# Window attention: o turned and projected ahead of P times V, scores late in the step

## The chip, the cores and the metric

One core of a Trainium2 chip runs one program. The metric is the device time of one execution in microseconds (us); the median of three runs of the kernel before is 3557.15 us (3555.45 to 3558.6).

## The reference, cut to what matters

The network has four layers on two images of 192 x 112 x 112: window attention with an MLP, a Sobel fusion, a ConvNeXt block with 7x7 taps, and a 13x13 depthwise convolution merged from seven branches. The change lies in the attention alone, which computes for each window of 8 x 8 pixels:

```
h = layernorm(x) * ln1_g + ln1_b
q, k, v = split(h @ qkv_w)                       # 8 heads of 24
attn = softmax(einsum('bnhd,bmhd->bhnm', q, k) * 24 ** -0.5)
o = einsum('bhnm,bmhd->bnhd', attn, v)
a = o @ proj_w + proj_b + x                      # goes on to the MLP
```

## The kernel before, in words

The two images make 196 blocks of 128 rows; a block is two windows of 64 pixels. `attention` (lines 289 to 667) writes one instruction stream for each engine, fully unrolled. `unrolled` (line 94) calls a body for steps t = 0, 1, 2, ..., and in a step each stage works on another block: `t.back(k)` is the block k steps behind. `LAG` is by how many steps the last stage trails. An engine runs its stream in the order written; between engines, only semaphores (`wait_ge`) order the work. All stages run in one software pipeline, in float32, except that the product with the QKV weights is made of high and low parts (float32r) in five matmuls.

A block goes through these stages, with the step in which each is done (AHEAD is 3):

- SP loads x of the block and, once in two blocks, the columns of x transposed (`xt`, lines 356 and 357; three buffers). From step 28 on it also issues one expansion of taps for the later convolutions in each step (line 385), 128 in all.
- VectorE takes the statistics (471, 476). For each pair of blocks POOL copies the columns to their high parts (413, 415) when QKV of an earlier pair is done, and forms 1/deviation (419, 424). VectorE forms the low parts in every second step (493, 494): high parts subtracted from the columns.
- t-3: TensorE multiplies h with the QKV weights in two halves (599, 605); VectorE scales the halves into rows of q and k (484, 487), ScalarE copies v (536); TensorE turns q and k (640), ScalarE copies them (542).
- t-4: scores (620) into PSUM banks 0 to 3; VectorE takes the maximum (499) and subtracts it ("shift", 503); ScalarE takes the exponential (546).
- t-5: TensorE turns P (648), ScalarE copies it (552).
- t-6: P times V (631); VectorE divides by the sums (509, 513), which gives o.
- t-7: TensorE turns o into a part of bank 2 (657), ScalarE copies it (558).
- t-8: projection into a part of bank 1 (665, 666). VectorE adds x (467) at t-9, at the head of its next step.

Because the scores, the turned o and the projection share banks 1 and 2, waits keep TensorE from writing there while another engine still reads: turning o waits until this step's scores are shifted (line 653, `upto(4)`), the projection likewise (662), and the scores wait for the copy of a turned o and an addition of x of earlier blocks (613, 615).

The order in a step before. TensorE: QKV, scores, P times V, turn q and k, turn P, turn o, project. VectorE: add x, statistics and aggregation, rows, low parts (every second step), maximum and shift, reciprocal and o. ScalarE: v, q and k, exponential, P, o.

Of the kernel before, what the change touches and what calls it, by code (L numbers as in the profile page):

```python
# [288 lines left out]
def attention(nc, a, d, X, PS, expanded, stack):  # L289
# [57 lines left out]
    HEAD, LAG = 28, AHEAD + 6  # L347
    taps = Taps(nc, a, d, X, s)

    with nc.Block() as block:  # L350
        @block.sync
        def _(sp):
            def columns(u):
                if u.reached(TR):
                    sp.wait_ge(q["h_ready"], u.n - TR + 1)
                sp.dma_start(xt[:, u.buf(TR), 0:256], d["xt"][u.n, 0:128, :]).then_inc(tloaded[u.buf(TR)], 16)
                sp.dma_start(xt[0:64, u.buf(TR), 256:512], d["xt"][u.n, 128:C, :]).then_inc(tloaded[u.buf(TR)], 16)

            def body(t):
                if t.reached(4):  # L360
                    sp.wait_ge(q["stats"], t.n - 3)
                if t.reached(XR):
                    sp.wait_ge(q["resid"], t.n - XR + 1)
                sp.dma_start(x[:, t.buf(XR), :], d["x"][t.n]).then_inc(loaded[t.buf(4)], 16)
                if t.j % 2 == 0:
                    columns(t.pair())

            w = a["L0_conv_qkv_w"]
            for at_, (lo, hi), slot in (((0, 128), (0, 128), 0), ((0, 64), (128, 192), 1), ((64, 128), (128, 192), 1)):
                sp.dma_start(raw[at_[0]:at_[1], slot, :], w[lo:hi, :]).then_inc(wloaded, 16)  # L370
                for i, name in enumerate(("ln1_g", "ln1_b")):
                    sp.dma_start(gb[at_[0]:at_[1], i, slot:slot + 1], a["L0_conv_" + name][lo:hi].rearrange("(p o) -> p o", o=1)).then_inc(wloaded, 16)
            sp.dma_start(wp[0:CH, :, :], a["L0_conv_proj_w"].rearrange("(k p) n -> p k n", k=KC)).then_inc(wloaded, 16)
            sp.dma_start(pbrow[96:97, :], a["L0_conv_proj_b"].partition_broadcast(1)).then_inc(wloaded, 16)
            for j in range(4):
                body(Step(0, j, 2 * NB))
            taps.load(sp)
            for j in range(4, NB):
                body(Step(0, j, 2 * NB))
                if j == HEAD - 4:  # L380
                    taps.store(sp)
                if j == HEAD - 1:
                    taps.all_stored(sp)
                if 0 <= j - HEAD < EXPANSIONS:
                    expand(sp, d, j - HEAD, expanded)

        @block.gpsimd
        def _(pool):
# [13 lines left out]
            def body(t):  # L402
# [7 lines left out]
                pool.wait_ge(tloaded[u.buf(TR)], 32 * (u.turn(TR) + 1))  # L410
# [3 lines left out]
                pool.wait_ge(q["h_high"], 2 * u.n + 1)  # L414
                nc.gpsimd.tensor_copy(hb[0:64, u.buf(2), :], xt[0:64, u.buf(TR), 256:512]).then_inc(q["h_high"], 1)
                both = slice(t.buf(4) - 1, t.buf(4) + 1)
                pool.wait_ge(q["h_high"], 2 * u.n + 2)
# [11 lines left out]
        def _(dve):  # L429
# [31 lines left out]
            def body(t):  # L461
                b = t.back(AHEAD + 6)
                if b.inside(NB):
                    if b.n == taps.FIRST:
                        taps.all_stored(dve)
                    dve.wait_ge(q["proj"], b.n + 1)
                    nc.vector.tensor_tensor(at(X, b.n), psPJ, x[:, b.buf(XR), :], ALU.add).then_inc(q["resid"], 1)  # L467
                b = t
                if b.inside(NB):
                    dve.wait_ge(loaded[b.buf(4)], 16 * (b.turn(4) + 1))  # L470
                    nc.vector.bn_stats(out=st[:, b.buf(2), :], in_=x[:, b.buf(XR), :]).then_inc(q["stats"], 1)
                    if b.reached(4):
                        dve.wait_ge(q["var_ok"], (b.n - 4) // 2 + 1)
                    dve.wait_ge(ready, READY)
                    dve.wait_ge(q["stats"], b.n + 1)
                    nc.vector.bn_aggr(out=mv[:, b.buf(4), :], in_=st[:, b.buf(2), :]).then_inc(q["aggr"], 1)
                b = t.back(AHEAD)
                if b.inside(NB):
# [3 lines left out]
                    if b.reached(2):  # L482
# [5 lines left out]
                                                   qkbias[:, HALF:QK].rearrange("p (h c) -> p h c", c=HD), ALU.mult, ALU.add).then_inc(q["b_kept"], 1)  # L488
                b = t.back(2)
                if b.inside(NB) and b.j % 2 == 0:  # L490
                    u = b.pair()
                    dve.wait_ge(q["h_high"], 2 * u.n + 2)
                    nc.vector.tensor_tensor(ha[1][:, u.buf(2), :], xt[:, u.buf(TR), 0:256], as_f32(ha[0][:, u.buf(2), :]), ALU.subtract)
                    nc.vector.tensor_tensor(hb[64:128, u.buf(2), :], xt[0:64, u.buf(TR), 256:512], as_f32(hb[0:64, u.buf(2), :]), ALU.subtract).then_inc(q["h_ready"], 1)
# [10 lines left out]
                b = t.back(AHEAD + 3)  # L505
                if b.inside(NB):
                    dve.wait_ge(q["pv"], b.n + 1)
                    o4 = psPV.rearrange("p (h e c) -> p h e c", h=4, e=2)
                    nc.vector.reciprocal(ri[:, b.buf(2), :].rearrange("p (h e o) -> p h e o", e=2, o=1), o4[:, :, :, HD:HD + 1]).then_inc(q["recip"], 1)
                    dve.wait_ge(q["recip"], b.n + 1)  # L510
                    if b.reached(2):
                        dve.wait_ge(q["ot"], b.n - 1)
                    nc.vector.tensor_tensor(o[:, b.buf(2), :].rearrange("p (e h c) -> p h e c", h=4, e=2), o4[:, :, :, 0:HD],
                                            view(ri[:, b.buf(2), :], [[2, 4], [1, 2], [0, HD]]), ALU.mult).then_inc(q["o_ready"], 1)
# [9 lines left out]
        def _(act):  # L524
            act.wait_ge(ready, READY)

            def body(t):
                b = t.back(AHEAD)
# [14 lines left out]
                b = t.back(AHEAD + 1)  # L543
                if b.inside(NB):
                    act.wait_ge(q["shifted"], b.n + 1)
                    nc.scalar.activation(p[:, b.buf(2), :], p[:, b.buf(2), :], ACT.Exp, scale=float(HD) ** -0.5).then_inc(q["probs"], 1)
# [6 lines left out]
                b = t.back(AHEAD + 4)  # L553
                if b.inside(NB):
                    act.wait_ge(q["ot"], b.n + 1)
                    if b.reached(2):
                        act.wait_ge(q["proj"], b.n - 1)
                    nc.scalar.activation(ot[0:CH, b.buf(2), :, :], psOT.rearrange("p (k n) -> p k n", k=KC), ACT.Identity).then_inc(q["ot_ready"], 1)
# [3 lines left out]
        def _(pe):  # L562
# [24 lines left out]
            def body(t):  # L587
# [19 lines left out]
                b = t.back(AHEAD + 1)  # L607
                if b.inside(NB):
                    pe.wait_ge(q["qk_ready"], b.n + 1)
                    if b.reached(1):  # L610
                        pe.wait_ge(q["shifted"], b.n)
                    if b.reached(4):
                        pe.wait_ge(q["ot_ready"], b.n - 3)
                    if b.reached(5):
                        pe.wait_ge(q["resid"], b.n - 4)
                    for e in range(2):
                        for w in range(2):
                            for hh in range(4):
                                part = qk[32 * hh:32 * hh + HD, b.buf(2), :, 64 * w:64 * w + 64]
                                last = nc.tensor.matmul(psS[64 * w:64 * w + 64, hh, 64 * e:64 * e + 64], part[:, e, :], part[:, 2 + e, :], start=True, stop=True)  # L620
                    last.then_inc(q["scores"], 1)
                b = t.back(AHEAD + 3)
                if b.inside(NB):
# [9 lines left out]
                    last.then_inc(q["pv"], 1)  # L633
                b = t.back(AHEAD)
# [15 lines left out]
                b = t.back(AHEAD + 4)  # L650
                if b.inside(NB):
                    pe.wait_ge(q["o_ready"], b.n + 1)
                    pe.wait_ge(q["shifted"], b.upto(4))
                    if b.reached(1):
                        pe.wait_ge(q["ot_ready"], b.n)
                    for k in range(KC):
                        last = nc.tensor.transpose(psOT[:, k * 128:(k + 1) * 128], o[:, b.buf(2), k * CH:(k + 1) * CH], ident[:, :])
                    last.then_inc(q["ot"], 1)
                b = t.back(AHEAD + 5)
                if b.inside(NB):  # L660
                    pe.wait_ge(q["ot_ready"], b.n + 1)
                    pe.wait_ge(q["shifted"], b.upto(5))
                    if b.reached(1):
                        pe.wait_ge(q["resid"], b.n)
                    nc.tensor.matmul(psPJ, ot[0:CH + 1, b.buf(2), 0, :], wp[0:CH + 1, 0, :], start=True, stop=False)
                    nc.tensor.matmul(psPJ, ot[0:CH, b.buf(2), 1, :], wp[0:CH, 1, :], start=False, stop=True).then_inc(q["proj"], 1)  # L666
# [1229 lines left out]
```

## Time and profile before

| | us |
|---|---|
| median of three runs | 3557.15 |
| the profiled execution, device time | 3557.03 |
| its span, first to last instruction | 3555.2 |
| first and last addition of x (line 467) | 54.0 and 994.4 |
| TensorE busy in the whole span | 3323.4 (93%) |
| VectorE, ScalarE, POOL busy | 2710.1, 2007.2, 1009.4 |

The attention fills about the first 995 us; the other stages follow behind a barrier. Times of rows are in us from the start of the span. In a timeline a row is: start, duration, engine, line, operation, output<-inputs with shapes, how many instructions were merged into it (the duration then spans them all), and in brackets the idle time of the engine before it with what ended it. PE is TensorE's matmul, PEld its weight load, DVE VectorE, ACT ScalarE; "issue" is time for which the profile shows no releaser.

### The profile page before, as it was taken

What the parts mean: (1) busy time and instruction counts of PE and PEld (TensorE: products, weight loads), DVE (VectorE), ACT (ScalarE), POOL (GpSimd) and SP (SyncE); (2) the same over time, 40 slices, a digit from 0 to 9 for tenths busy, and PEclk for the clock granted to TensorE, in tenths of its full rate; (3) what the DMA queues carried; (4) which work ended last, traced back from release to release, by engine and by line L of the source; (5) the groups of instructions that cost most, each with busy time, mean ns of one, the idle gap of its engine ahead of it and who ended that gap; (6) DMA issues with size and microseconds to landing.
All of it is one profiled execution on the core that took longest, in us unless ns stands there. A gap on an engine that the chain in (4) does not pass through costs nothing. (4 is left out here: it accounts for less than half of the span.)

```text
span 3555.2 us, 86842 instructions
## 1 busy us (share of the span) xinstructions
PE 3323.4 (93%) x31288; PEld 3198.8 (90%) x31288; DVE 2710.1 (76%) x6661; ACT 2007.2 (56%) x5410; POOL 1009.4 (28%) x1955
## 2 busy tenths in 40 slices
PE   7899999999979999999987869999999899989999
PEld 5788888888879999999987869998999899989999
DVE  6777777777747676767668989998999788875554
ACT  4666666666634444444435655667999655532222
POOL 2111111111124444444422320004444456640000
PEclk9999999999989999999999989999999999999999
DMA  2466677741102111212137866654555688777775
GB/s 57 129 204 204 201 248 244 247 157 43 33 21 55 51 51 51 54 48 57 45 99 240 265 198 209 196 172 135 170 165 163 197 232 235 235 227 227 223 230 173
DMA packets 465374, 549.96 MB, mean 155 GB/s; under 512 B 77237, under 2 KB 324282, under 8 KB 464954
## 3 DMA queue, kind: packets, MB, share of 16 engines
q1 hardware_dynamic: 439610, 525.14, 49.2%
q10 hardware_dynamic: 25344, 19.27, 1.7%
q8 instruction: 257, 4.21, 0.5%
q14 instruction: 163, 1.34, 0.1%
HBM read 398.88 MB, written 258.67 MB: 185 GB/s over the span
## 5 line engine op out<-in xcount | busy, mean ns | idle before, releaser
L1468 PE MATMUL PS<-dw_grid,dw_mats 128*128 128x196 f32 (+1 forms) x3840 | 627.0, 327 | 34.7 <-DVE dw_mats L1400 34.7
L1468 PEld LDWEIGHTS PS<-dw_grid,dw_mats 128*128 128x128 f32 x3840 | 626.2, 192 | 35.2 <-issue 35.1
L1396 DVE COPY dw_grid<-X 32x392 f32<-32x392 f32 (+1 forms) x480 | 290.2, 605 | 163.6 <-PE PS L1468 149.3
L1283 PE MATMUL PS<-mlp_w,mlp_hid 128*128 128x192 f32 x2352 | 414.4, 326 | 0.5 <-ACT mlp_hid L820 0.5
L536 ACT ACTIVATE att_vbd<-PS,att_rs 64x96 f32<-64x96 f32 x784 | 265.0, 338 | 252.0 <-DVE att_rows L487 244.6
L1283 PEld LDWEIGHTS PS<-mlp_w,mlp_hid 128*128 128x128 f32 x2352 | 378.6, 190 | 0.8 <-ACT mlp_hid L820 0.8
L1823 PE MATMUL PS<-grn_gain,down_hi 128*128 128x384 f32 x1176 | 353.2, 362 | 10.6 <-POOL X_low L1776 10.6
L820 ACT ACTIVATE mlp_hid<-PS,mlp_b 128x256 f32<-128x256 f32 x588 | 246.5, 470 | 113.5 <-PE PS L811 113.5
L1776 POOL TENSOR_TENSOR X_low<-X,down_hi 128x128 fp32r<-128x128 f32 x196 | 208.9, 1066 | 152.9 <-ACT down_hi L1786 152.9
L1435 ACT ACTIVATE dw_res<-PS,dw_brow 128x196 f32<-128x196 f32 x192 | 81.3, 423 | 299.1 <-PE PS L1468 299.1
L1824 PE MATMUL PS<-grn_gain,down_low 128*128 128x192 f32 x980 | 247.4, 252 | 0.0
L1210 DVE TENSOR_TENSOR mlp_x<-PS,X 128x192 f32<-128x192 f32 x196 | 70.1, 358 | 223.3 <-PE PS L1283 143.3
L1134 POOL COPY X<-mlp_x 128x192 f32<-128x192 f32 x196 | 111.7, 570 | 436.1 <-DVE mlp_x L1210 435.6
L1823 PEld LDWEIGHTS PS<-grn_gain,down_hi 128*128 128x128 f32 x1176 | 222.9, 190 | 10.7 <-issue 10.7
L820 ACT ACTIVATE hid_hid<-PS,hidw_b 128x256 f32<-128x256 f32 x490 | 200.8, 471 | 35.9 <-PE PS L811 35.4
L1064 PE MATMUL PS<-sobel_wf,sobel_edge 128*128 128x192 f32 x1176 | 199.0, 329 | 0.0
L1795 DVE TENSOR_TENSOR down_low<-down_hid,down_hi 128x640 fp32r<-128x640 f32 x196 | 162.9, 831 | 45.4 <-ACT down_hi L1786 44.8
L1064 PEld LDWEIGHTS PS<-sobel_wf,sobel_edge 128*128 128x128 f32 x1176 | 193.2, 192 | 0.0
L1824 PEld LDWEIGHTS PS<-grn_gain,down_low 128*128 128x128 f32 x980 | 188.9, 193 | 0.0
L1259 ACT ACTIVATE mlp_strips<-PS 96x128 f32<-96x128 f32 x392 | 77.4, 291 | 175.7 <-PE PS L1300 175.7
L811 PE MATMUL PS<-mlp_ha_hi,mlp_wa_hi 128*128 128x256 f32 x588 | 175.2, 298 | 0.0
L467 DVE TENSOR_TENSOR X<-PS,att_x 128x192 f32<-128x192 f32 x196 | 70.1, 358 | 135.8 <-PE PS L666 132.2
(254 smaller groups left out, 9792.0 us busy)
## 6 DMA issues: line engine op xcount, KB each, us to landing
scratch_hid<-hid_hid SPq DMA_DIRECT2D x196, 320.0 KB, 3.4
down_hid<-scratch_hid SPq DMA_DIRECT2D x196, 320.0 KB, 3.6
scratch_wide<-scratch_taps SPq DMA_DIRECT2D x64, 960.0 KB
dw_raw<-scratch_wide SPq DMA_DIRECT2D x96, 640.0 KB, 4.3
scratch_wide<-scratch_taps SPq DMA_DIRECT2D x64, 768.0 KB
dw_raw<-scratch_wide SPq DMA_DIRECT2D x96, 512.0 KB, 3.6
scratch_u<-mlp_u SPq DMA_DIRECT2D x56, 378.0 KB, 3.0
att_x<-in_x SPq DMA_DIRECT2D x196, 96.0 KB, 2.0
```

Source lines behind the costliest of these rows:

```text
L536: last = nc.scalar.activation(vbd[64 * e:64 * e + 64, b.buf(4), w, :, e, 0:HD], src, ACT.Identity, scale=rs[64 * w:64 * w + 64, b.buf(4):b ...
L811: last = nc.tensor.matmul(self.psU[i][:, e * 256:(e + 1) * 256], w[:, m], h, start=(j == 0), stop=(j == len(terms) - 1))
L820: last = nc.scalar.activation(place(m), self.psU[i][:, e * 256:(e + 1) * 256], ACT.Gelu, bias=self.b1[:, m:m + 1])
L1064: last = nc.tensor.matmul(self.psF(t, j), self.edge[:, t.buf(2), k, j, :], self.wf[:, k, :], start=False, stop=(k == self.KT - 1 and (j % ...
L1134: nc.gpsimd.tensor_copy(at(X, b.n), x1[:, b.buf(2), :]).then_inc(q["kept"], 1)
L1283: last = nc.tensor.matmul(psD[i], hid[:, p.buf(2), m, i * 128:(i + 1) * 128], w2[:, m, :], start=(m == 0), stop=(m == MC - 1))
L1396: last = nc.vector.tensor_copy(dst, src)
L1468: last = nc.tensor.matmul(dst[:, :, ys, :], m, src, start=(i == 0), stop=(i == len(steps) - 1))
L1776: nc.gpsimd.tensor_tensor(X_low[b.n][:, :], kept(b), as_f32(hi[:, b.buf(HR), KEPT, :]), ALU.subtract).then_inc(q["low_kept"], 1)
L1795: nc.vector.tensor_tensor(low[:, b.buf(R)], hid[:, b.buf(R)], as_f32(hi[:, b.buf(HR), 0:KEPT, :]), ALU.subtract).then_inc(q["low"], 1)
L1823: nc.tensor.matmul(both, hi[:, b.buf(HR), m, :], g.gain[img][:, m, :, :].rearrange("p e c -> p (e c)"), start=(m == 0), stop=False)
L1824: last = nc.tensor.matmul(ps(b, 0), rest, g.gain[img][:, m, 0, :], start=False, stop=False)
```

## The change

TensorE's order in a step becomes QKV, turn o, project, P times V, scores, turn q and k, turn P. Turning o and projecting work on the same blocks as before (t-7 and t-8) but wait for one shift less, that of the step before. The scores wait for a copy of the turned o and an addition of x that are one block younger: those of this step. VectorE's order becomes rows, statistics, add x, aggregation, low parts, reciprocal and o, maximum and shift; x is added at t-8 instead of t-9, so LAG falls by one. ScalarE takes the exponential first and one step later, then the copy of o, then v, q and k, and P. The last 64 of the 192 columns of `xt` are loaded twice, into both halves of the partitions; POOL's second copy covers 128 partitions instead of 64, and the second low part is formed in place in the upper half. The order of the moved blocks is given here with their changed waits; their other lines are as before.

```diff
-    HEAD, LAG = 28, AHEAD + 6
+    HEAD, LAG = 28, AHEAD + 5
# SP
-                sp.dma_start(xt[0:64, u.buf(TR), 256:512], d["xt"][u.n, 128:C, :]).then_inc(tloaded[u.buf(TR)], 16)
+                for e in range(2):
+                    sp.dma_start(xt[64 * e:64 * e + 64, u.buf(TR), 256:512], d["xt"][u.n, 128:C, :]).then_inc(tloaded[u.buf(TR)], 16)
# POOL
-                pool.wait_ge(tloaded[u.buf(TR)], 32 * (u.turn(TR) + 1))
+                pool.wait_ge(tloaded[u.buf(TR)], 48 * (u.turn(TR) + 1))
...
-                pool.wait_ge(q["h_high"], 2 * u.n + 1)
-                nc.gpsimd.tensor_copy(hb[0:64, u.buf(2), :], xt[0:64, u.buf(TR), 256:512]).then_inc(q["h_high"], 1)
+                nc.gpsimd.tensor_copy(hb[:, u.buf(2), :], xt[:, u.buf(TR), 256:512]).then_inc(q["h_high"], 1)
+                pool.wait_ge(q["h_high"], 2 * u.n + 2)
# VectorE: rows (484, 487) now first, then bn_stats of block t, then
+                b = t.back(AHEAD + 5)
...
+                    dve.wait_ge(q["proj"], b.n + 1)
+                    nc.vector.tensor_tensor(at(X, b.n), psPJ, x[:, b.buf(XR), :], ALU.add).then_inc(q["resid"], 1)
# then bn_aggr of block t, then the low parts, of which the second is
-                    nc.vector.tensor_tensor(hb[64:128, u.buf(2), :], xt[0:64, u.buf(TR), 256:512], as_f32(hb[0:64, u.buf(2), :]), ALU.subtract).then_inc(q["h_ready"], 1)
+                    nc.vector.tensor_tensor(hb[64:128, u.buf(2), :], xt[64:128, u.buf(TR), 256:512], as_f32(hb[64:128, u.buf(2), :]), ALU.subtract).then_inc(q["h_ready"], 1)
# then reciprocal and o (509, 513) of block t-6, then maximum and shift (499, 503) of block t-4
# ScalarE: exponential first, one step later; then the copy of o; then v, q and k, and P
-                b = t.back(AHEAD + 1)
+                b = t.back(AHEAD + 2)
                 if b.inside(NB):
                     act.wait_ge(q["shifted"], b.n + 1)
# TensorE: behind QKV
+                b = t.back(AHEAD + 4)
+                if b.inside(NB):
+                    pe.wait_ge(q["o_ready"], b.n + 1)
+                    pe.wait_ge(q["shifted"], b.upto(3))
...
+                    last.then_inc(q["ot"], 1)
+                b = t.back(AHEAD + 5)
+                if b.inside(NB):
+                    pe.wait_ge(q["ot_ready"], b.n + 1)
+                    pe.wait_ge(q["shifted"], b.upto(4))
...
# then P times V (631), then the scores, in front of the turning of q and k (640) and of P (648)
+                b = t.back(AHEAD + 1)
+                if b.inside(NB):
+                    pe.wait_ge(q["qk_ready"], b.n + 1)
+                    if b.reached(1):
+                        pe.wait_ge(q["shifted"], b.n)
+                    if b.reached(3):
+                        pe.wait_ge(q["ot_ready"], b.n - 2)
+                    if b.reached(4):
+                        pe.wait_ge(q["resid"], b.n - 3)
...
```

## Rows read from the trace of the kernel before

**Rows 1.** Stretches: length, busy time and instructions of each engine, granted clock, DMA share, GB/s.

```profile
90.00:700.00 610.00, 554.55 (x8984) 492.75 (x8984) 482.32 (x1252) 414.56 (x997) 113.30 (x250) 1.00 0.66 210
```

**Rows 2.** Line 467: its group (min/median/max ns, first and last start), one stretch.

```profile
L467 DVE TENSOR_TENSOR X<-PS,att_x x196: 357/358/359, 54.0 to 994.4; 128x192 f32<-128x192 f32 x196
...
200.00:700.00 500.00, 36.86 (x103) 1.00 0.69 225
```

**Rows 3.** Timeline, a step without low parts: TensorE's weight loads.

```profile
604.57 0.19 PEld L599 LDWEIGHTS PS<-att_wa_hi,att_ha_hi 128*128 128x128 f32 x1
...
606.14 0.35 PEld L620 LDWEIGHTS PS<-att_qk 24*64 24x64 f32 x32 [0.16 <-issue]
...
606.56 0.58 PEld L631 LDWEIGHTS PS<-att_vbd,att_pt 128*64 128x64 f32 x16
...
607.19 0.42 PEld L640 LDWEIGHTS PS<-att_ident,att_rows 128*128 128x128 f32 x4
...
607.58 0.47 PEld L648 LDWEIGHTS PS<-att_ident,att_p 128*128 128x128 f32 x4
...
608.25 0.17 PEld L657 LDWEIGHTS PS<-att_ident,att_o 128*96 128x96 f32 x2 [0.20 <-issue]
```

**Rows 4.** Timeline, VectorE in the same step.

```profile
604.93 0.36 DVE L467 TENSOR_TENSOR X<-PS,att_x 128x192 f32<-128x192 f32 x1 [0.68 <-PE PS L666]
...
605.20 0.35 DVE L471 BATCH_NORM_STATS2 att_st<-att_x 128x6 f32<-128x192 f32 x1
...
605.68 0.18 DVE L476 BATCH_NORM_AGGREGATE att_mv<-att_st 128x2 f32<-128x6 f32 x1
...
605.81 0.52 DVE L484 SCALAR_TENSOR_TENSOR att_rows<-PS,att_rs,att_qkbias 128x288 f32<-128x288 f32 x1
...
606.25 0.32 DVE L487 SCALAR_TENSOR_TENSOR att_rows<-PS,att_rs,att_qkbias 128x96 f32<-128x96 f32 x1
...
606.76 0.69 DVE L499 TENSOR_REDUCE att_mx<-PS 128x8 f32<-128x512 f32 x1 [0.18 <-PE PS L620]
...
607.48 0.69 DVE L503 TENSOR_TENSOR att_p<-PS,att_mx 128x512 f32<-128x512 f32 x1
...
608.09 0.20 DVE L509 RECIPROCAL att_ri<-PS 128x8 f32<-128x8 f32 x1
...
608.32 0.36 DVE L513 TENSOR_TENSOR att_o<-PS,att_ri 128x192 f32<-128x192 f32 x1
```

**Rows 5.** Timeline, the step before: low parts, maximum, turning o.

```profile
601.19 0.57 DVE L493 TENSOR_TENSOR att_ha_lo<-att_xt,att_ha_hi 128x256 fp32r<-128x256 f32 x1
...
602.32 0.69 DVE L499 TENSOR_REDUCE att_mx<-PS 128x8 f32<-128x512 f32 x1
...
603.81 0.17 PEld L657 LDWEIGHTS PS<-att_ident,att_o 128*96 128x96 f32 x2 [1.05 <-issue]
```

**Rows 6.** Timeline, the pipeline draining: addition of x, next projection.

```profile
992.92 0.36 DVE L467 TENSOR_TENSOR X<-PS,att_x 128x192 f32<-128x192 f32 x1 [1.08 <-PE PS L666]
993.40 0.30 PEld L665 LDWEIGHTS PS<-att_wp,att_ot 97*128 97x128 f32 x2 [0.81 <-issue]
```

**Rows 7.** Timeline, the pipeline filling, up to 35 us.

```profile
34.24 0.35 PEld L620 LDWEIGHTS PS<-att_qk 24*64 24x64 f32 x32 [0.16 <-issue]
...
34.35 0.32 DVE L487 SCALAR_TENSOR_TENSOR att_rows<-PS,att_rs,att_qkbias 128x96 f32<-128x96 f32 x1 [1.37 <-PE PS L605]
34.48 0.40 POOL L413 CAST att_ha_hi<-att_xt 128x256 fp32r<-128x256 f32 x1 [5.03 <-PE PS L605]
...
34.72 0.31 PEld L640 LDWEIGHTS PS<-att_ident,att_rows 128*128 128x128 f32 x3
```

**Rows 8.** Timeline, the last step with low parts, when POOL has no copies left.

```profile
971.23 0.42 DVE L493 TENSOR_TENSOR att_ha_lo<-att_xt,att_ha_hi 128x256 fp32r<-128x256 f32 x1
...
972.10 0.69 DVE L499 TENSOR_REDUCE att_mx<-PS 128x8 f32<-128x512 f32 x1
```

**Rows 9.** Transfers of 0 to 1000 us: issues, KB each, median us to landing.

```profile
att_xt<-in_xt SPq DMA_DIRECT2D x98, 64.0 KB, 2.3
```

More of the change, by code:

```diff
@@ L413, in body @@
                 nc.gpsimd.tensor_copy(ha[0][:, u.buf(2), :], xt[:, u.buf(TR), 0:256]).then_inc(q["h_high"], 1)
-                pool.wait_ge(q["h_high"], 2 * u.n + 1)
-                nc.gpsimd.tensor_copy(hb[0:64, u.buf(2), :], xt[0:64, u.buf(TR), 256:512]).then_inc(q["h_high"], 1)
+                nc.gpsimd.tensor_copy(hb[:, u.buf(2), :], xt[:, u.buf(TR), 256:512]).then_inc(q["h_high"], 1)
+                pool.wait_ge(q["h_high"], 2 * u.n + 2)
                 both = slice(t.buf(4) - 1, t.buf(4) + 1)
-                pool.wait_ge(q["h_high"], 2 * u.n + 2)
                 pool.wait_ge(q["aggr"], t.n + 1)
@@ L461, in body @@
             def body(t):
[L462 to L476, printed above, removed]
                 b = t.back(AHEAD)
@@ L488, in body @@
                                                    qkbias[:, HALF:QK].rearrange("p (h c) -> p h c", c=HD), ALU.mult, ALU.add).then_inc(q["b_kept"], 1)
+                b = t
+                if b.inside(NB):
+                    dve.wait_ge(loaded[b.buf(4)], 16 * (b.turn(4) + 1))
+                    nc.vector.bn_stats(out=st[:, b.buf(2), :], in_=x[:, b.buf(XR), :]).then_inc(q["stats"], 1)
+                b = t.back(AHEAD + 5)
+                if b.inside(NB):
+                    if b.n == taps.FIRST:
+                        taps.all_stored(dve)
+                    dve.wait_ge(q["proj"], b.n + 1)
+                    nc.vector.tensor_tensor(at(X, b.n), psPJ, x[:, b.buf(XR), :], ALU.add).then_inc(q["resid"], 1)
+                b = t
+                if b.inside(NB):
+                    if b.reached(4):
+                        dve.wait_ge(q["var_ok"], (b.n - 4) // 2 + 1)
+                    dve.wait_ge(ready, READY)
+                    dve.wait_ge(q["stats"], b.n + 1)
+                    nc.vector.bn_aggr(out=mv[:, b.buf(4), :], in_=st[:, b.buf(2), :]).then_inc(q["aggr"], 1)
                 b = t.back(2)
@@ L493, in body @@
                     nc.vector.tensor_tensor(ha[1][:, u.buf(2), :], xt[:, u.buf(TR), 0:256], as_f32(ha[0][:, u.buf(2), :]), ALU.subtract)
-                    nc.vector.tensor_tensor(hb[64:128, u.buf(2), :], xt[0:64, u.buf(TR), 256:512], as_f32(hb[0:64, u.buf(2), :]), ALU.subtract).then_inc(q["h_ready"], 1)
+                    nc.vector.tensor_tensor(hb[64:128, u.buf(2), :], xt[64:128, u.buf(TR), 256:512], as_f32(hb[64:128, u.buf(2), :]), ALU.subtract).then_inc(q["h_ready"], 1)
+                b = t.back(AHEAD + 3)
+                if b.inside(NB):
+                    dve.wait_ge(q["pv"], b.n + 1)
+                    o4 = psPV.rearrange("p (h e c) -> p h e c", h=4, e=2)
+                    nc.vector.reciprocal(ri[:, b.buf(2), :].rearrange("p (h e o) -> p h e o", e=2, o=1), o4[:, :, :, HD:HD + 1]).then_inc(q["recip"], 1)
+                    dve.wait_ge(q["recip"], b.n + 1)
+                    if b.reached(2):
+                        dve.wait_ge(q["ot"], b.n - 1)
+                    nc.vector.tensor_tensor(o[:, b.buf(2), :].rearrange("p (e h c) -> p h e c", h=4, e=2), o4[:, :, :, 0:HD],
+                                            view(ri[:, b.buf(2), :], [[2, 4], [1, 2], [0, HD]]), ALU.mult).then_inc(q["o_ready"], 1)
                 b = t.back(AHEAD + 1)
@@ L504, in body @@
                                             view(mx[:, b.buf(2), :], [[2, 4], [1, 2], [0, 64]]), ALU.subtract).then_inc(q["shifted"], 1)
[L505 to L514, printed above, removed]
                 if t.n == 12:
@@ L527, in body @@
             def body(t):
+                b = t.back(AHEAD + 2)
+                if b.inside(NB):
+                    act.wait_ge(q["shifted"], b.n + 1)
+                    nc.scalar.activation(p[:, b.buf(2), :], p[:, b.buf(2), :], ACT.Exp, scale=float(HD) ** -0.5).then_inc(q["probs"], 1)
+                b = t.back(AHEAD + 4)
+                if b.inside(NB):
+                    act.wait_ge(q["ot"], b.n + 1)
+                    if b.reached(2):
+                        act.wait_ge(q["proj"], b.n - 1)
+                    nc.scalar.activation(ot[0:CH, b.buf(2), :, :], psOT.rearrange("p (k n) -> p k n", k=KC), ACT.Identity).then_inc(q["ot_ready"], 1)
                 b = t.back(AHEAD)
@@ L542, in body @@
                     nc.scalar.activation(qk[:, b.buf(2), :, :].rearrange("p c n -> p (c n)"), psQT, ACT.Identity).then_inc(q["qk_ready"], 1)
-                b = t.back(AHEAD + 1)
-                if b.inside(NB):
-                    act.wait_ge(q["shifted"], b.n + 1)
-                    nc.scalar.activation(p[:, b.buf(2), :], p[:, b.buf(2), :], ACT.Exp, scale=float(HD) ** -0.5).then_inc(q["probs"], 1)
                 b = t.back(AHEAD + 2)
@@ L552, in body @@
                     nc.scalar.activation(pt[:, b.buf(2), :, :].rearrange("p h n -> p (h n)"), psPT, ACT.Identity).then_inc(q["pt_ready"], 1)
[L553 to L558, printed above, removed]
             unrolled(NB, LAG, body)
@@ L606, in body @@
                     last.then_inc(q["half_b"], 1)
-                b = t.back(AHEAD + 1)
+                b = t.back(AHEAD + 4)
                 if b.inside(NB):
-                    pe.wait_ge(q["qk_ready"], b.n + 1)
+                    pe.wait_ge(q["o_ready"], b.n + 1)
+                    pe.wait_ge(q["shifted"], b.upto(3))
                     if b.reached(1):
[L611 to L621, printed above, removed]
+                        pe.wait_ge(q["ot_ready"], b.n)
+                    for k in range(KC):
+                        last = nc.tensor.transpose(psOT[:, k * 128:(k + 1) * 128], o[:, b.buf(2), k * CH:(k + 1) * CH], ident[:, :])
+                    last.then_inc(q["ot"], 1)
+                b = t.back(AHEAD + 5)
+                if b.inside(NB):
+                    pe.wait_ge(q["ot_ready"], b.n + 1)
+                    pe.wait_ge(q["shifted"], b.upto(4))
+                    if b.reached(1):
+                        pe.wait_ge(q["resid"], b.n)
+                    nc.tensor.matmul(psPJ, ot[0:CH + 1, b.buf(2), 0, :], wp[0:CH + 1, 0, :], start=True, stop=False)
+                    nc.tensor.matmul(psPJ, ot[0:CH, b.buf(2), 1, :], wp[0:CH, 1, :], start=False, stop=True).then_inc(q["proj"], 1)
                 b = t.back(AHEAD + 3)
@@ L633, in body @@
                     last.then_inc(q["pv"], 1)
+                b = t.back(AHEAD + 1)
+                if b.inside(NB):
+                    pe.wait_ge(q["qk_ready"], b.n + 1)
+                    if b.reached(1):
+                        pe.wait_ge(q["shifted"], b.n)
+                    if b.reached(3):
+                        pe.wait_ge(q["ot_ready"], b.n - 2)
+                    if b.reached(4):
+                        pe.wait_ge(q["resid"], b.n - 3)
+                    for e in range(2):
+                        for w in range(2):
+                            for hh in range(4):
+                                part = qk[32 * hh:32 * hh + HD, b.buf(2), :, 64 * w:64 * w + 64]
+                                last = nc.tensor.matmul(psS[64 * w:64 * w + 64, hh, 64 * e:64 * e + 64], part[:, e, :], part[:, 2 + e, :], start=True, stop=True)
+                    last.then_inc(q["scores"], 1)
                 b = t.back(AHEAD)
@@ L649, in body @@
                     last.then_inc(q["pt"], 1)
[L650 to L666, printed above, removed]
             unrolled(NB, LAG, body)
```

## The prediction, made before the changed kernel ran

> **What bounds the kernel now.** I read the page's parts 1 and 2 first, then the stretches, then the attention stage step by step in the timeline, then the waits. The change touches attention alone. In 90 to 700 us TensorE is busy for 555 of 610 us, VectorE for 482, ScalarE for 415, and the granted clock is 1.00 [rows 1]. No engine is full, so an order of waits sets the pace, and the reader has to find the loop. VectorE's addition of x (line 467) marks one block: 103 in 500 us, 4.854 us a block [rows 2].
>
> The loop shows in one step without low parts [rows 3]. From the loads of TensorE: QKV at 604.57, scores 1.57 later, P times V 0.42 later, the turning of q and k 0.63 later, of P 0.39 later; that turning is four 128 by 128 transposes like the one before, so TensorE is free another 0.39 later, at 607.97. It starts to turn o only at 608.25, because line 653 holds it until VectorE has shifted this same step's scores: the shift starts at 607.48 and o's turning 0.77 later [rows 3, 4]. VectorE in its turn idles 0.68 until the projection is out [rows 4]. So the loop is: turn o to QKV 0.76 (603.81 to 604.57 [rows 3, 5]), QKV to scores 1.57, scores to maximum 0.62, maximum to shift 0.72, shift to turn o 0.77 [rows 3, 4]: 4.44, just the distance of 603.81 to 608.25 [rows 3, 5]. In every second step the low parts stand ahead of the maximum; two steps take 2 x 4.854 = 9.71, so that step takes 5.27.
>
> **The change part by part.** TensorE's order becomes QKV, turn o, project, P times V, scores, turn q and k, turn P. Its own work without waits is the same groups: 1.57 + 0.76 + 0.63 + 0.42 + 0.39 + 0.39 = 4.16 [rows 3, 5].
>
> Turning o now needs the shift of the step before. That takes the 4.44 loop apart. In its place: the scores write banks 1 and 2 beside the projection and the turned o, so they now wait for this step's addition of x (three blocks back instead of four) and ScalarE's copy of the turned o. From turning o to VectorE's addition takes 1.12 (603.81 to 604.93 [rows 4, 5]); from that addition to TensorE's next work 0.48, as in the drain, 992.92 to 993.40 [rows 6]. So turn o to scores takes 1.60, where TensorE's work between (0.76 + 0.63) fills 1.39: a new wait of about 0.2. The new loop is 1.12 + 0.48 + scores 0.42 + 0.39 + 0.39 + QKV 1.57 = 4.37.
>
> VectorE's own side. Time 0 is the start of QKV, in the step with low parts. Turn o 1.57, projection out 2.69. The second half of the rows starts 0.11 behind the scores' old place, as at 34.35 against 34.24 [rows 7], so at 1.68; statistics at 2.00 (0.32 later, its duration), done by 2.27 (0.27 [rows 4]): ahead of 2.69. The addition goes at 2.69, the aggregation at 2.96 (0.27 behind an operation of this shape), the low parts at 3.09 (0.13 [rows 4]). What do they cost? 1.13 while POOL's copies run (601.19 to 602.32 [rows 5]), 0.87 at the end, where POOL has none left (971.23 to 972.10 [rows 8]). POOL's first copy starts 0.24 behind the scores' old place (34.48 against 34.24 [rows 7]), at 1.81; two copies of 0.40 or so are over by 2.7, ahead of 3.09. So I take 0.87 and keep 1.13 as the other end. The second copy now has 128 partitions as the first has, and the low part's input starts at partition 64; neither changes the elements in a partition, so 0 for both. Reciprocal at 3.96, o at 4.19 (0.23), maximum at 4.46 (0.27, as for an output of this shape), shift at 5.18 (0.72), next turning of o at 5.95 at the earliest (0.77) [rows 4]. TensorE: scores 2.69 + 0.48 = 3.17, QKV of the next step at 4.37, turn o at 5.94. VectorE lasts longer by 0.01: the step is 4.38. QKV needs the low parts at 4.37; they end at 3.93, 0.4 ahead.
>
> The step without low parts: turn o 5.95, addition 7.07, scores 7.55, next QKV 8.75, next turn 10.32: 4.37. VectorE is free from the shift at 5.18 + 0.61 = 5.79; rows 5.79 and 6.23, statistics 6.55, free 6.82, ahead of 7.07. Aggregation 7.34, reciprocal 7.47, o 7.70, maximum 8.17 (scores + 0.62), shift 8.89, which allows the turning at 9.66, with 0.66 to spare [rows 4]. The pair: 8.75, or 4.375 a step against 4.854, 0.479 less.
>
> ScalarE is busy 68% now [rows 1]. Its exponential is put first and waits for the last step's shift, with the copy of o behind it, which the scores await: shift 5.18 + duration 0.69, exponential about 0.6, copy about 0.4 (estimates from 128x512 and 128x192 operations, [rows 4]) and a hand-off of 0.1 give 7.0, ahead of the scores at 7.55; if that cover were gone, the scores would wait by the excess. SP issues one more 64 KB transfer in two steps; the columns landed in 2.3 us [rows 9], while three pairs' buffers give over two steps. Cost 0; if it came late, POOL's copies, then the low parts, then QKV would wait in this order. If the transfers are slowed by load, that is rival three.
>
> How many steps? 196 additions stand between 54.0 and 994.4 [rows 2]; those of filling and draining go at another pace (the last at 1.4 us, 992.92 to 994.4 [rows 2, 6]), so I count 188 steps. 188 x 0.479 = 90 us. Filling and draining: one step less in LAG, but the last block's chain of softmax, P times V and projection stays, so 0, give or take 3. The profiled execution took 3557.03 (span 3555.2 and 1.8 around it), 0.12 below the median of the runs: 3557 - 90 = 3467.
>
> **Rivals.** One: QKV to the next group is shorter. The 1.57 holds an idle 0.16 ahead of the scores [rows 3]. If turning o doesn't need it, TensorE's loop is 4.21, VectorE's 4.38 binds in every second step: (4.21 + 4.38) / 2 = 4.295, 188 x 0.559 = 105, 3452; with VectorE quicker too, 4.21, 3436. For it: QKV and the turning of o both use all rows. Against: the gap may belong to the waits, which stand there too.
>
> Two: the low parts still meet POOL's copies or start late. VectorE's loop is 4.38 + 0.26 = 4.64, the pair 9.01, 4.505 a step: 188 x 0.349 = 66, 3491. For it: 1.13 is what most steps show now [rows 5]. Against: the 0.4 us between 2.7 and 3.09.
>
> Three: the transfers don't keep up. The DMA share is 0.69 at 225 GB/s in 200 to 700 [rows 2], where 128 steps each issue one expansion of taps. If that is all the queues give, those 128 steps stay as they are and 60 gain: 29 us, 3528. Against: 0.69 leaves room for 11% more speed and 3% more bytes, and the landings stay at 2.3 [rows 9].
>
> Four, on the other side: TensorE's borders. The new order has three that no step has now (projection to P times V, P times V to scores, scores to turning). The dearest border in the rows idles 0.16, before the scores [rows 3]; scores to turning, seen while filling, takes 0.48 (34.24 to 34.72) against 0.42 to P times V, so 0.06 more [rows 3, 7]. At 0.16 each the three eat 0.48 and nothing is gained: that is the point from which it decides. At twice that, 0.96, a step takes 5.335: 188 x 0.481 = 90 more, 3647. Against: the 0.06 that is seen.
> The Trainium skill (TensorEngine Tiling (Array Packing), section Key Properties) says that a change of tiling mode drains TensorE. By it all three of these borders drain, but so do three now (QKV to scores, scores to P times V, P times V to turning), and the trace shows at most 0.16 there, so by that rule the sum stays at 3467 unless the new drains are the longer ones.
>
> That the change doesn't do what it says (turning o goes on waiting for something of its own step) would give about 3557; o of line 513 and the shift both lie in the step before, so I see nothing left.
>
> **How the numbers follow.** Forecast 62%, its own range 3455 to 3487; rival one 11%, two 12%, three 6%, four 7%, no effect 2%. The range 3435 to 3505 leaves out three, four, no effect and little more. This kernel's measurements tell 0.2% (7 us) from no change. Faster: forecast, one, two, three and a part of four, 0.92; within 0.2%: 0.03; slower 0.05.
>
> **What would show it.** Right: some 114 additions of x in 500 us of the middle; turning o no longer idles in front, while the scores do by some 0.2 with the addition of x as releaser; low parts at 0.42 each; TensorE's share in the stage up from 0.91 to about 1.0; stages behind attention as before. Wrong: the low parts at 0.57 (rival two), VectorE waiting on x or POOL on columns (three), idle TensorE before P times V, the scores or the turnings with no releaser (four).

## The result, and the profile after

The changed kernel took 3470.84 us (median of 4 runs, 3464.34 to 3473.01) against 3557.15; the ratio is 0.9754, 95% interval 0.9738 to 0.9771. The forecast was 3467 and the range 3435 to 3505. The profiled execution took 3469.23, 87.8 less than that of before; the last addition of x (now line 483) moved from 994.4 [rows 2] to 906.2, 88.2 earlier, so all of it lies in the attention.

First the stretch of [rows 1], with the same columns:

```profile
90.00:700.00 610.00, 601.55 (x9881) 542.26 (x9880) 514.33 (x1378) 459.35 (x1099) 115.78 (x274) 1.00 0.76 243
```

Then line 483, its group and one stretch, as in [rows 2], and a stretch in which no expansion of taps is issued any more:

```profile
L483 DVE TENSOR_TENSOR X<-PS,att_x x196: 340/358/359, 51.1 to 906.2; 128x192 f32<-128x192 f32 x196
...
200.00:700.00 500.00, 40.45 (x113) 1.00 0.79 256
720.00:880.00 160.00, 13.19 (x37) 1.00 0.18 51
```

TensorE is busy for 602 of 610 us [rows 1: 555], and 113 blocks pass in 500 us [rows 2: 103]. The distances from one addition to the next are 4.26 in most steps without low parts and 4.44 in most with them; their mean in 200 to 700 is 4.43, since some take up to 5.5; from 720 to 880 none takes over 4.5. Before they were 4.43 and 5.30, with three exceptions in 200 to 700.

A step with low parts in the timeline, at a time when no expansion of taps is issued: TensorE's loads, VectorE and a copy of POOL (601 is QKV, 616 turn o, 635 P times V, 651 scores, 659 and 667 the turnings; 483 add x, 495 and 496 low parts, 505 o).

```profile
801.40 0.36 DVE L483 TENSOR_TENSOR X<-PS,att_x 128x192 f32<-128x192 f32 x1 [0.29 <-PE PS L625]
...
802.71 0.47 PEld L667 LDWEIGHTS PS<-att_ident,att_p 128*128 128x128 f32 x4
...
803.15 0.19 PEld L601 LDWEIGHTS PS<-att_wa_hi,att_ha_hi 128*128 128x128 f32 x1
...
804.46 0.26 PEld L616 LDWEIGHTS PS<-att_ident,att_o 128*96 128x96 f32 x2
...
805.26 0.40 POOL L415 CAST att_hb<-att_xt 128x256 fp32r<-128x256 f32 x1
...
805.55 0.55 PEld L635 LDWEIGHTS PS<-att_vbd,att_pt 128*64 128x64 f32 x16 [0.23 <-issue]
805.66 0.36 DVE L483 TENSOR_TENSOR X<-PS,att_x 128x192 f32<-128x192 f32 x1 [0.29 <-PE PS L625]
...
806.02 0.39 DVE L495 TENSOR_TENSOR att_ha_lo<-att_xt,att_ha_hi 128x256 fp32r<-128x256 f32 x1
806.16 0.36 PEld L651 LDWEIGHTS PS<-att_qk 24*64 24x64 f32 x32
806.43 0.42 DVE L496 TENSOR_TENSOR att_hb<-att_xt,att_hb 64x256 fp32r<-64x256 f32 x1
806.59 0.42 PEld L659 LDWEIGHTS PS<-att_ident,att_rows 128*128 128x128 f32 x4
806.88 0.21 DVE L501 RECIPROCAL att_ri<-PS 128x8 f32<-128x8 f32 x1
806.97 0.47 PEld L667 LDWEIGHTS PS<-att_ident,att_p 128*128 128x128 f32 x4
807.13 0.36 DVE L505 TENSOR_TENSOR att_o<-PS,att_ri 128x192 f32<-128x192 f32 x1
...
807.60 0.19 PEld L601 LDWEIGHTS PS<-att_wa_hi,att_ha_hi 128*128 128x128 f32 x1 [0.16 <-issue]
```

Turning o follows QKV without a gap (1.31 behind its start), where it idled up to 1.05 before [rows 5]. TensorE's order now costs 1.31 + 1.09 + 0.61 + 0.43 + 0.38, and 0.44 to the next QKV as in the step before (802.71 to 803.15): 4.26, the whole of a step without low parts. Two idle times of the weight loads are left: 0.23 ahead of P times V in every step, with no releaser, and 0.16 ahead of the QKV that follows low parts. (The rows of the matmuls, whose ends are modelled, list no idle time there.) That QKV starts 0.11 behind the end of o (807.13 + 0.36): it writes bank 5, from which o is read (the wait on `o_ready` in front of QKV, line 597 of before).

### The profile page after: what moved, and what is told of

Read it like the earlier page. It is cut to its first block and busy times, and to the rows that moved or that the text cites. A ratio compares the mean times of both kernels' runs of the same rounds, so it can differ in the third digit from the quotient of the medians.

```text
span 3467.4 us, 86941 instructions
## 1 busy us (share of the span) xinstructions
PE 3313.6 (96%) x31288; PEld 3201.2 (92%) x31288; DVE 2685.8 (77%) x6661; ACT 2013.8 (58%) x5410; POOL 1001.8 (29%) x1955
## 5 line engine op out<-in xcount | busy, mean ns | idle before, releaser
L554 ACT ACTIVATE att_qk<-PS 128x512 f32<-128x512 f32 x196 | 117.4, 599 | 127.4 <-PE PS L659 127.2
```

What stands on the lines that cost most here:

```text
L554: nc.scalar.activation(qk[:, b.buf(2), :, :].rearrange("p c n -> p (c n)"), psQT, ACT.Identity).then_inc(q["qk_ready"], 1)
```

## The experiments

All times are medians; ratios are against the kernel before, run on the same chip.

**E1, low parts at the head of VectorE's step.**

```diff
 # VectorE, body(t)
+    low parts of pair (t-2)/2           # was behind bn_aggr
     rows 484, 487 (block t-3)
-    bn_stats (block t)
+    bn_stats (block t)                  # if t is odd
     add x (block t-8)
+    bn_stats (block t)                  # if t is even: a step with low parts
     bn_aggr; reciprocal and o; maximum and shift
```

> Low parts formed at the head of VectorE's step, statistics behind the addition of x in that step. Theory A (read from the changed kernel's trace): steps without low parts are set by TensorE's own 4.26 us; steps with them take 4.44 because QKV must wait until o is read (both use bank 5) and the low parts stand ahead of o. With o 0.87 earlier that wait goes: both kinds of step 4.26, 94 pairs x 0.18 = 17 us less than the changed kernel's 3471, 3454. Theory B (the prediction's): the loops through the addition of x (4.37) and through the shift (4.38) set the pace; the first stays, so 3471 within 3 us.

Measured: 3455.03 (3452.07 to 3461.8), ratio 0.9715 (0.9701 to 0.9730). Regular steps are 4.26 of both kinds. A regular step with low parts in E1 (466 low part, 489 add x, 509 o, 605 QKV):

```profile
810.17 0.19 PEld L605 LDWEIGHTS PS<-att_wa_hi,att_ha_hi 128*128 128x128 f32 x1
...
810.88 0.42 DVE L466 TENSOR_TENSOR att_ha_lo<-att_xt,att_ha_hi 128x256 fp32r<-128x256 f32 x1
...
812.68 0.36 DVE L489 TENSOR_TENSOR X<-PS,att_x 128x192 f32<-128x192 f32 x1 [0.18 <-PE PS L629]
...
813.75 0.36 DVE L509 TENSOR_TENSOR att_o<-PS,att_ri 128x192 f32<-128x192 f32 x1
...
814.43 0.19 PEld L605 LDWEIGHTS PS<-att_wa_hi,att_ha_hi 128*128 128x128 f32 x1
```

o now ends 0.32 ahead of QKV, and QKV has no idle time in front. Theory A's wait is the one. Its size: the regular pair lost the 0.18, but the irregular steps grew (mean step 4.37 in 200 to 700, 0.11 above 4.26), so by the ratios to before the gain over the changed kernel is 10 (against E6, the changed kernel once more) to 14 us, not 17. The loop through the addition of x, on which the prediction rested, does not bind at 4.37: both kinds of step are shorter.

**E2, the expansions moved to the MLP stage.**

```diff
 # SP, attention
-                if 0 <= j - HEAD < EXPANSIONS:
-                    expand(sp, d, j - HEAD, expanded)
 # SP, MLP, behind each of its 56 stores to v
+                    for i in range(done * EXPANSIONS // (NS * KC), (done + 1) * EXPANSIONS // (NS * KC)):
+                        expand(sp, d, i, expanded)
```

> The 128 expansions of taps are issued in the MLP stage instead of the attention. Theory A: the irregular steps of the changed kernel (mean step 4.43 against 4.35 from the regular 4.44 and 4.26; gaps inside groups of matmuls without a wait) come from the transfers of these expansions; without them the attention shows no irregular step and is 0.08 x 188 = 15 us shorter: 3456, if the MLP stage hides them. Rival: TensorE's instructions come late because it runs them off faster, whatever is transferred; irregular steps stay and the time is 3471 or above.

Measured: 3484.85 (3483.0 to 3486.0), ratio 0.9796 (0.9781 to 0.9811): by the ratios 15 to 19 us slower than the changed kernel. Inside the attention theory A holds. This is the stretch 200 to 700 of E2:

```profile
200.00:700.00 500.00, 500.00 (x8275) 450.44 (x8274) 427.59 (x1150) 382.51 (x919) 97.15 (x230) 1.00 0.20 55
```

TensorE's matmuls show no gap, the mean step is 4.36, and none in the stretch is longer than 4.5. In the changed kernel the same stretch has gaps like this one, inside a group of score matmuls that has a wait only in front (six run, the seventh comes 0.63 later):

```profile
607.83 0.34 PE L651 MATMUL PS<-att_qk 24*64 24x64 f32 x6
608.80 0.47 PE L651 MATMUL PS<-att_qk 24*64 24x64 f32 x26 [0.63 <-issue]
```

So the transfers of the expansions make them. What comes late there, instructions or something else, no row names. The attention ended only 3 earlier (last addition at 903.0), not 15, for two reasons. The 0.08 of a mean step holds only while expansions are issued: over the 113 steps from 200 to 700 it is 9 us, and behind 720 the changed kernel has no irregular step that E2 could save. And one early step, which comes ahead of the first expansion, took 11.4 instead of 5.9; in E1, E3, E6, E7 and E9 that step takes 5.5 to 8.8, and no row says why. Then the Sobel stage lost more than the attention gained: its loads, the first of which the code issues behind 121 of the 128 expansions, kept VectorE waiting 22.6 us against 8.4. E2's wait, then the changed kernel's:

```profile
DVE sobel_edge L987 <- DMA sobel_xu<-scratch_u: 22.6, 3, 18.6
```

```profile
DVE sobel_edge L989 <- DMA sobel_xu<-scratch_u: 8.4, 2, 7.2
```

The half of the expectation on the whole time failed: the stages behind the attention do not hide the transfers. They took 19 us more than in the changed kernel, 14 of them in this wait; where the other 5 went was not traced.

**E3 and E7, the old copies in the changed kernel; E6, the changed kernel beside E7.**

```diff
-                for e in range(2):
-                    sp.dma_start(xt[64 * e:64 * e + 64, u.buf(TR), 256:512], ...)
+                sp.dma_start(xt[0:64, u.buf(TR), 256:512], ...)
-                nc.gpsimd.tensor_copy(hb[:, u.buf(2), :], xt[:, u.buf(TR), 256:512])
+                nc.gpsimd.tensor_copy(hb[0:64, u.buf(2), :], xt[0:64, u.buf(TR), 256:512])
-                hb[64:128] = xt[64:128] - hb[64:128]
+                hb[64:128] = xt[0:64] - hb[0:64]
...                                      # POOL's waits as before
```

> The changed kernel with the columns loaded once, POOL's second copy on 64 partitions and the low part written across the halves, as before. Theory A: the gain is one of order alone, the copies run ahead of the low parts either way: 3471 within 4 us, low parts at 0.40 to 0.42 us. Rival: the new copies are what shortens the low parts from 0.57 and 0.52; then the pair grows by 0.26 and the time by 94 x 0.26 = 24 us to 3495.

> The changed kernel with the old copies (columns loaded once) again. Theory A: regular steps 4.44 and 4.26 as in the changed kernel; the 6 us by which it was faster come from fewer irregular steps, as 98 transfers of 64 KB less share the queues with the expansions, and stay: 3465. Rival: they were scatter between runs, and both kernels agree within 2 us.

> The changed kernel once more, beside the next one on the same chip, to tell whether loading the columns twice costs: 3471 within 4 us.

Measured: E3 3464.59 (ratio 0.9738, 0.9721 to 0.9754); E7 3461.11 (0.9731, 0.9717 to 0.9746) beside E6 3465.06 (0.9744, 0.9729 to 0.9758). E3's low parts:

```profile
L495 DVE TENSOR_TENSOR att_ha_lo<-att_xt,att_ha_hi x98: 390/393/444, 26.6 to 881.6; 128x256 fp32r<-128x256 f32 x98
...
L496 DVE TENSOR_TENSOR att_hb<-att_xt,att_hb x98: 418/419/517, 27.0 to 882.1; 64x256 fp32r<-64x256 f32 x98
```

0.39 and 0.42, as short as with the new copies: the rival that the copies shorten them is out. POOL's copies are over (805.26 + 0.40 above) before the low parts start at 806.02, by order alone. Whether loading the columns twice costs anything stays half open: both pairs put the old copies ahead, by 6 and by 4 us, and the mean step in 200 to 700 was 4.37 and 4.38 with them, 4.43 and 4.42 without, but the intervals of the ratios overlap.

**E4, P times V right behind QKV.**

```diff
 # TensorE, body(t)
     QKV
+    P times V
     turn o; project
-    P times V
     scores; turn q and k; turn P
```

> TensorE takes P times V right behind QKV, ahead of turning o and the projection; all else as in the changed kernel. Theory A: turning o starts 0.6 later, the addition of x 1.2 behind it, the scores 0.5 behind that, then 0.43 + 0.38 + 0.44 to the next QKV: 1.31 + 0.16 + 0.60 + 1.20 + 0.50 + 1.25 = 5.02 a step, 188 x 0.59 = 111 more, about 3580, slower than before, with TensorE idle ahead of the scores. Rival: all that matters is that turning o is freed of this step's shift; then about 3471.

Measured: 3661.6 (two runs), ratio 1.0293 (1.0273 to 1.0314), slower than before; steps 5.21 and 5.55. In E4 (601 is QKV, 618 P times V, 628 turn o):

```profile
802.81 0.19 PEld L601 LDWEIGHTS PS<-att_wa_hi,att_ha_hi 128*128 128x128 f32 x1
...
804.52 0.58 PEld L618 LDWEIGHTS PS<-att_vbd,att_pt 128*64 128x64 f32 x16 [0.35 <-issue]
...
805.15 0.17 PEld L628 LDWEIGHTS PS<-att_ident,att_o 128*96 128x96 f32 x2
...
806.27 0.36 DVE L483 TENSOR_TENSOR X<-PS,att_x 128x192 f32<-128x192 f32 x1 [1.24 <-PE PS L637]
...
806.74 0.49 PEld L651 LDWEIGHTS PS<-att_qk 24*64 24x64 f32 x32 [0.81 <-issue]
806.77 0.60 PE L651 MATMUL PS<-att_qk 24*64 24x64 f32 x32 [0.54 <-DVE X L483]
```

Here the loop of the prediction is alive: turn o to the addition 1.12, addition to scores 0.47, both as forecast from before, and TensorE's loads idle 0.81. The estimate of 5.02 lacked 0.2 for P times V, which stands behind the first half of the rows (1.71 from QKV to P times V, not 1.47), and in steps with low parts the wait for o. Freeing turning o of the shift is not enough; it has to stand ahead of P times V.

**E5, the new copies alone in the kernel before** (E3's edit the other way round).

> The kernel before with only the copies of the change: columns loaded twice, POOL's second copy on 128 partitions, low part in place. Order theory: POOL's copies still run beside the low parts, these stay at 0.57 and 0.52, and the time stays at 3557 within 4 us. Rival (the copies bring part of the gain): low parts at 0.42, 0.26 less in 98 steps, 25 us, 3532.

Measured: 3553.34, ratio 0.9990 (0.9980 to 0.9999); low parts at 0.569 and 0.522 in the median, steps 4.43 and 5.30. The copies alone bring 0.1%, about as little as the measurement can tell from no change, and not the 25 us of the rival; POOL still works beside the low parts there.

**E8, projection ahead of turning o.**

```diff
 # TensorE, body(t)
     QKV
-    turn o (t-7); project (t-8)
+    project (t-8); turn o (t-7)
     P times V; scores; turn q and k; turn P
```

> The changed kernel with the projection ahead of the turning of o (one block apart, so neither needs the other in its step). Theory A: the addition of x comes 0.24 earlier, so in a step with low parts o is read 0.24 earlier and QKV's wait of 0.18 goes; P times V now follows transposes (0.27 long) instead of projections (0.33), and if its 0.23 is the draining of the last matmul, 0.06 goes too: both kinds of step 4.20 to 4.26, 17 to 28 us less, 3443 to 3454. Rival: the scores then wait for ScalarE's copy of the turned o, which starts 0.52 later and has the exponential in front of it; steps grow, 3471 or above.

Measured: 3475.93 (3472.88 to 3480.37), ratio 0.9772 (0.9757 to 0.9787), 11 above the changed kernel on the same chip (E6); both kinds of step are 4.39. TensorE in E8 (539 is ScalarE's copy of o):

```profile
804.62 0.55 PEld L635 LDWEIGHTS PS<-att_vbd,att_pt 128*64 128x64 f32 x16 [0.18 <-issue]
804.73 0.38 ACT L539 ACTIVATE att_ot<-PS 96x256 f32<-96x256 f32 x1 [0.89 <-PE PS L624]
...
805.33 0.38 PEld L651 LDWEIGHTS PS<-att_qk 24*64 24x64 f32 x32 [0.17 <-issue]
...
806.61 0.19 PEld L601 LDWEIGHTS PS<-att_wa_hi,att_ha_hi 128*128 128x128 f32 x1
```

Each part of A shows: QKV (at 806.61, behind low parts) no longer waits for o, and the idle time ahead of P times V fell from 0.23 to 0.18. So does the rival: the scores idle 0.17, starting 0.22 behind the copy of o. The sum goes to the rival.

**E9, low parts at the head, old copies, expansions spread over 168 steps.**

```diff
-                if 0 <= j - HEAD < EXPANSIONS:
-                    expand(sp, d, j - HEAD, expanded)
+                for k in range(EXPANSIONS):
+                    if HEAD + k * (NB - HEAD) // EXPANSIONS == j:
+                        expand(sp, d, k, expanded)
```

> Low parts at the head of VectorE's step, the old copies, and the 128 expansions spread over the 168 steps that are left instead of one in each of 128. Theory A: all regular steps 4.26; irregular ones fewer in a step, as 24% less is transferred beside it, but they go on to the end of the attention: 3455 of the low parts at the head, less 0 to 4 for the copies and 0 to 4 for the spreading: 3447 to 3455. Rival: the irregular steps depend on the number of transfers alone, so the spreading brings nothing: 3451 to 3455.

Measured: 3449.12 (3443.84 to 3451.27), ratio 0.9695 (0.9682 to 0.9708), the fastest of all, by the ratios 17 to 21 us ahead of the changed kernel. TensorE's matmuls leave 0.6 us of 500 idle, and the mean step is 4.28, with one step in the stretch over 4.5:

```profile
200.00:700.00 500.00, 499.44 (x8376) 457.66 (x8374) 433.73 (x1167) 395.93 (x933) 101.49 (x235) 1.00 0.64 204
```

The time lies in theory A's range and 2 us below the rival's, which is less than its runs scatter. Against E1 two things differ, the copies and the spreading; which of them thinned the irregular steps was not tried apart.

**E10, VectorE's order of before under TensorE's new order.**

```diff
 # VectorE, body(t)
-    rows; bn_stats; add x; bn_aggr; low parts; reciprocal and o; maximum and shift
+    add x; bn_stats; bn_aggr; rows; low parts; maximum and shift; reciprocal and o
```

> The changed kernel's orders of TensorE and ScalarE with VectorE's order of before (addition of x first, rows behind it, reciprocal and o last). Theory A: TensorE's order alone is worth nothing: rows come behind the addition (1.31 + 1.20 + 0.27 + 0.48 + 0.13 = 3.39 into the step), P times V waits for the first half of them (4.0), scores 0.6 later, maximum, shift, reciprocal and o 0.62 + 0.72 + 0.61 + 0.23, and QKV waits until o is read (0.47): 7.2 a step at least, 188 x 2.8 = 526 more, about 3990. Rival: the order on TensorE carries the gain, VectorE's order a little of it: below 3557.

Measured: 4136.55 (two runs), ratio 1.1630 (1.1609 to 1.1651). Regular steps are 7.42, 0.2 over the estimate. Only the order is that of before: x is still added at t-8, as the scores of the new order need it, so the addition at the head of the step waits for this step's own projection, and the rows stand behind it. Before, it was the projection of the step before, and the wait was 0.68 [rows 4]. VectorE at that place in E10:

```profile
811.66 0.36 DVE L467 TENSOR_TENSOR X<-PS,att_x 128x192 f32<-128x192 f32 x1 [2.62 <-PE PS L625]
```

TensorE's order under this order of VectorE is a loss; it needs the new one. Some steps took 8.8 to 9.5, and the granted clock fell, which the estimate did not have (columns as in rows 1, the clock third from the end):

```profile
200.00:300.00 100.00, 70.38 (x867) 60.86 (x866) 44.76 (x120) 42.12 (x96) 10.10 (x24) 0.78 0.40 127
```

## Why the prediction was right, and where its steps were not

Its centre is borne out: the step was held by turning o behind this step's shift; with that wait moved back by one step turning o no longer idles, and TensorE is busy for 602 of 610 us instead of 555. The copies are no part of it (E3, E5). The 90 us came out as 88 in the attention and 86 in the medians. But several terms were off and cancelled.

- **"QKV 1.57" to turn o.** It is 1.31. Rival one had this right: the idle 0.16 of [rows 3] belonged to the scores behind it; the other 0.10 is in no term of the forecast.
- **TensorE's own 4.16.** It is 4.26: QKV took 0.26 less, but turning o and projecting took 1.09 instead of 0.76, and the turning of P 0.44 instead of 0.39. Of the 0.33, 0.23 is the new idle time at the border from projection to P times V (rival four's place, at half of what that rival needed to cancel the gain). The Trainium skill (TensorEngine Tiling (Array Packing), section Key Properties) says that a change of tiling mode drains TensorE. This border changes the mode and idles, 0.23 here and 0.18 behind transposes (E8); but P times V to scores and scores to turning change it too, and there the rows show no idle time, so the rule alone does not say which border pays.
- **"The new loop ... 4.37".** Its hand-offs were about right (addition to scores 0.47 in E4; turn o to addition 1.20 here, 1.12 there), but with turn o 0.26 earlier the scores are released at 805.66 + 0.48 = 806.14, just when P times V is through (806.16). The sign that the forecast named, scores that idle 0.2 for the addition of x, does not show. With measured terms this loop is 1.20 + 0.47 + 0.43 + 0.38 + 0.44 + 1.31 = 4.23, and TensorE's own work 4.26: the work comes out as the bound, but by so little that no run here tells the two apart.
- **"The step is 4.38" with low parts.** It is 4.44, and not by the shift: QKV waits for o. The forecast looked for what holds turning o ("I see nothing left") and did not put QKV's wait on `o_ready` into its schedule; by its own numbers o ends at 4.19 + 0.36 and frees QKV only at 4.66, not 4.37. E1 shows the wait and its price. With this wait in it the forecast would have been 26 us higher (0.28 in every second step, 94 of them).
- **Low parts 0.87**, free of POOL's copies: measured 0.86 (806.02 to 806.88). Rival two is out.
- **Transfers at no cost.** Not quite: regular steps average 4.35, all steps from 200 to 700 4.43, so 9 us of these 113 steps go in irregular ones, which E2 ties to the expansions (4.36 without them). Rival three's place was right, its mechanism not: the loads were never late. Why the kernel before had hardly any irregular step stays open. Its idle time ahead of turning o, 0.20 to 1.05 in every step [rows 3, 5], may have hidden such delays; or 225 GB/s [rows 2] was too little to make them: E9, without that idle time, has only one at 204 GB/s.

The forecast schedule of 4.375 a step thus stood 0.03 above the regular 4.35 and 0.05 below the mean 4.43. By the measured steps, regular ones went from (4.43 + 5.30) / 2 = 4.865 to 4.35, which is 97 us in 188 steps, and irregular ones took 9 back. So the mechanism was right, but that 3467 came so near the 3471 is luck: errors of both signs in its terms cancelled.

## What to carry to other kernels

A wait that closes a loop within a step (here TensorE, scores, VectorE, shift, TensorE) is worth taking back by one step, but only if the orders of the other engines are moved with it: with VectorE's order of before the kernel was 580 us slower than before (E10), with one group of TensorE in another place 104 (E4). ScalarE's new order was not tried alone. When such a schedule is worked out, put in every wait on a shared bank for every group, those of groups that do not move too; each engine's last reading of a bank is a candidate. And once an engine has become the bound, small delays on it cost time, so the next gain lies in what disturbs it (E1, E9).

## What the runs showed of the hardware that was not expected

- The idle time of the loads at a border of TensorE's groups differs with the pair of neighbours: 0.16 from QKV to scores, 0.23 from projection to P times V, 0.18 from turning o to P times V; from QKV to turning o, from P times V to scores and from scores to turning the view lists none (it lists 0.15 and more).
- With transfers of the expansions beside it TensorE lost time in gaps without a wait, and not in proportion to the rate. In 200 to 700 us of one profiled execution each, the mean step lies 0.08 above the regular one at 256 GB/s (DMA share 0.79; 0.11 in E1 at 257), 0.03 at 249 GB/s (E3, E7), 0.02 at 204 (E9), and at 55 (E2, share 0.20) no step is irregular.
- In E10 TensorE is busy 65 to 70% of a stretch and the granted clock there is 0.78 to 0.91, a mean over its two levels of 1.2 and 2.4 GHz; in 200 to 700 us it was 1.00 in every other kernel here.
